# All eight groups of a mixture-of-experts layer sorted by expert, in units of 1, 2, 2, 2 and 1 groups

## The diff under test

The last unit is no longer dense: all five are routed, scattered and run block by block. The units are 1, 2, 2, 2 and 1 groups, with 15, 23, 23, 23 and 15 blocks: 99 where there were 84. The lanes e and o, their buffers and waits go, and the strings of all engines are new; TensorE's is shown. In it 84 letters g stood before, 68 ahead of the last u (the last step of attention on TensorE) and 16 behind it; now there are 99, 58 ahead and 41 behind. The first g stood behind 64 letters u and now stands behind 43 (there are 16 to a group). The twelve semaphores of the gates' steps on VectorE become one that counts, vsum waits for the vmean before it, and a gather reads a view cut to the unit's blocks. The last group's transpose of x2 no longer waits for the squares of the group before and the slots of the unit before.

```diff
-UNITS = (2, 2, 2, 1, 1)
+UNITS = (1, 2, 2, 2, 1)
 ORDER = {
-    "T": "appppaaapapapappaaqpppppamppmaupmauumaaumpaaqaumuumuqumuuauaquuuuqaamamuauamauauqamuhumuhuamqauhuuum"
-         "qahamuauhuaumqamaumauumuquauhuuqmhaumahuumuhaqmahuauuauaqraamamumumuuqauauuhuqmhamuahuaumauhqamauhau"
-         "umuxqggugudgdmxagumgumdqdhugudgmudaxuhagmgqdhdamuaguhudmudgxhaqguauudugadgdradgxamgadgmdqmduguudmxug"
-         "hgqadumuuguadghdqmdahadumxuuhuaqmguhuugumgqmdumuudmuxgqgdauauuguhdqgmdghdaxmaghgmdahdgmduhuudgxugdrg"
-         "dgdqdgxaugdgdgdgduuaxugdgqdagdmdmdumxuumggugdhdgxqmguguudhudgdgdmxqhggdmdgdgdhxumgdhgdgdgdruxugdugdg"
-         "dgdqxuguudgudgdddxgggdhdgxeegedeghdedgehdexhgeghedgededgodexgegedgedoegdededeoeeeeoeeoeeeoeeeoeo",
+    "T": "appppaaapapapappaaqpppppamppamuaumaaumappauaqmumuuaumqaumuuuaqaumuuaumqaamuaamuuahuqmuhuuamuahqmuhuu"
+         "amuahqauuuauaqramamuamumuuqhuumuahuamqhuxmuugaghuamqauhuuaumqamgmuadamuuguahqdxgmudhuuamughqamudhuug"
+         "mudahqaduaugxarugumamdmqgdamudaugudhuagxmqgduhgmduugduhdqamudauhuumqxugguahuagudadgamxamgqmgdauamuud"
+         "hguaqdmdgxuhgmuughuadqmahdgdmudguhuxaugqduaugudugdardgxamgdgmdqamdgdmuguxauhaugqdamgdhgdumuuduadqham"
+         "uxuuhuqmgguhuuaugqmdmudmuuxmugqguduuhugqdmghdmdghxumghgmdhdgdgduuxrgduqgdgdgduxuugdgdgdgduxgdgdgdddh"
+         "xgghdgdgxhgdhdgdhdggxrgdgddgdgxdgdgdgdgxdgdgdgdgxddggdgddxgggdgdxgdgdgdgdxgdgddgdgxdgdgdgdd",
...
-    BLOCKS = [(2 * n * N + E * 127) // 128 for n in UNITS[:LAST]] + [0]
+    BLOCKS = [(2 * n * N + E * 127) // 128 for n in UNITS]
...
-            if u == LAST:
-                return {
-                    "r": [(("choose",), "V")],
-                    "w": [(("score",), "G"), (("all weigh",), "V"), (("sexp",), "A"), (("all weigh2",), "V")],
-                    "e": [(("all " + part, e, f), "T" + ("A" if part == "gate" or f else "") +
-                           ("G" if part == "up" and f else "V")) for e in range(E) for f in range(FB)
-                          for part in ("gate", "up")],
-                    "o": [(("all down", e), "TV") for e in range(E)],
-                    "f": [(("stats", 0), "V"), (("rstd3", 0), "G"), (("finish", 0), "A"), (("store", 0), "S")],
-                }.get(letter, [])
...
-                    if g < GROUPS - 1:
-                        pe.wait_ge(*decay_out((g + 1) * HALVES + BEHIND))
-                    else:
-                        pe.wait_ge(*hidsq_out(g * G - 1))
-                        pe.wait_ge(*routed(LAST - 1, "slot"))
+                    pe.wait_ge(*decay_out(min((g + 1) * HALVES + BEHIND, GROUPS * HALVES - 1)))
...
-                    pe.matmul(banks[f][:], guw[:, e, s, cols], all_xT[:].rearrange("e b s -> e (b s)"), start=True, stop=True)\
-                        .then_inc((all_u if s else all_g).sem, 1)
...
-                    for i in range(G):
-                        for f in range(FB):
-                            ins = pe.matmul(all_y[:, i * D:(i + 1) * D], all_hid[e % 2][f][:, i * S:(i + 1) * S], dwT[:, e, f, :],
-                                            start=(f == 0), stop=(f == FB - 1))
-                    ins.then_inc(all_y_ps.sem, 1)
...
-                        pool.indirect_dma_start(t[:, k, :], None, ys_d[u % 2],
+                        pool.indirect_dma_start(t[:, k, :], None, ys_d[u % 2][0:BLOCKS[u] * 128, :],
```

More of the change, by code:

```diff
@@ new lines @@
+    "A": "aaaaapapppaapppppamppamuaumaaauaumppmuuumuanmuauumuaaumuuuanmaamuamuauhumuhuuamunhamuhuuamuahuauuuna"
+         "aamamumumuuhuumuahunwmahuxmuuagghuamuauuhunmamamuamuuaudgghdxgmudhuuamunghmuahuudmuadghauduagxuunmam"
+         "dgamdgamuduaugdhugxmgduhgmudugdunhdwamuduuhuaxmugugahuaundgadgmxamaggdmuamuuahdugfddmxuhggmuughuadnm"
+         "hdadumdughuxugagduuaugudngdadgxmgdgmdamdaumdguxuahguagwdmgdhguduumdundahumuuauhxmgguuuhungamdmudmuum"
+         "uxguguudhungdmghdfmdghxmughgmdfhdgdgduuxgdugdgdgduxuuwgdgdgdgdunxgdgdgdddhxgghdgdgxhgdhdgdhdggxgdgdd"
+         "fgdgxdgdgdgdwfxgdgdgdgdgxddggdgddxgggdgdxgdgdgdgdxgdgddfdggxdgdgdfgddf",
@@ new lines @@
+    "V": "vpappppaaaaapaqvqaaaqqaqqnavaqqnavqnaqnanahqqahnaqhqahnaqhqranrqanqanqqhavwhnaqqwanhhaqqgghanqvqnang"
+         "ahqqaghgnqqhanahgqhrqgrnaagqgqnganvghaqggqahgwgnqqhwnahqaqggahfngffganffnqqgavghaqgqaghhgqqnaghaghnq"
+         "gqgrgngargngaqgqnwaghgqgagqaghwnqqhanaqqhgghnfqgqffnfqqngfhgfqfghffqgghfanhgghrgrggqqgnggwwggggnggng"
+         "nhgghgghfgfhghfrggffggfffgfgrgfggwwgggggggggggggfggfgfffggffggfffgggfffff",
+    "G": "vcakkkavkaknakvknnkankakvwknsnsakssnkakvknnkankakwvsnsnksssaksssnkfkffafnvnkfkaknakvwnssnksssssksank"
+         "fffakfnfnkffffkfnwssssssssnnffffffffwfssfssfffffffffffffff",
@@ L52 @@
+    "S": "lclllbbbblxxxbbbblxbbbybbbybblbbybyxxxbbbbxbbybfbxbbybbxbbybbbbybbbbybxxyxbbbxbbbybfbxbbfybbxbbybbbb"
+         "ybbbbxxybyxbbbbxbybbbxbbybfbxbybbbfbybbbxxybbbyxbbbbxbbybbbbybfyfyf",
 }
@@ L365, in decoder_kernel @@
         gates_ps = stage("gates_ps")
[L366 to L371, removed]
+        fexp_out, fln_out = stage("fexp_out"), stage("fln_out")
+        gated = Steps(sem("gated"), "f fneg logf cumf arow arowhi amax arow2 amaxhi mrow amax2 maxrows0")
+        maxrows1_out, arows_out = stage("maxrows1_out"), stage("arows_out")
         am_ps, expm_out, expm_e_out = stage("am_ps"), stage("expm_out"), stage("expm_e_out")
@@ L606, in _ @@
             done(pool.memset(headmask[:], 0.0))
-            for lead in (0, HG):
+            for first in (0, HG):
                 done(pool.memset(head_in[:], 1.0))
-                done(pool.affine_select(out=head_in[:], in_=head_in[:], pattern=[[-DH, HG]], base=-DH * lead,
+                done(pool.affine_select(out=head_in[:], in_=head_in[:], pattern=[[-DH, HG]], base=-DH * first,
                                         channel_multiplier=1, compare_op=ALU.is_ge, fill=0.0))
-                done(pool.affine_select(out=head_in[:], in_=head_in[:], pattern=[[DH, HG]], base=DH * lead + DH - 1,
+                done(pool.affine_select(out=head_in[:], in_=head_in[:], pattern=[[DH, HG]], base=DH * first + DH - 1,
                                         channel_multiplier=-1, compare_op=ALU.is_ge, fill=0.0))
@@ L664, in ab @@
                 elif step == "spread":
-                    pool.wait_ge(*arow2_out(g))
+                    pool.wait_ge(*gated(g, "arow2"))
                     if g == 0:
@@ L751, in c @@
                     pool.tensor_tensor(nmr3[:], negmean3[:], rstd3[:], ALU.mult).then_inc(nmr3_out.sem, 1)
[L752 to L758, removed]
             walk("G", ab, c)
@@ L816, in ab @@
                     else:
-                        pe.wait_ge(*arow_out(g - 1))
+                        pe.wait_ge(*gated(g - 1, "arow"))
                     pe.wait_ge(*xT_sb(g))
@@ L862, in ab @@
                 elif step == "am":
-                    pe.wait_ge(*mrow_out(g))
+                    pe.wait_ge(*gated(g, "mrow"))
                     pe.matmul(psA[0][:, 0:GH], mrow[:], ident[0:GH, 0:GH], start=True, stop=True)\
@@ L869, in ab @@
                     if k == 0:
-                        pe.wait_ge(*maxrows0_out(g))
+                        pe.wait_ge(*gated(g, "maxrows0"))
                         pe.wait_ge(*arows_out(g))
                         pe.wait_ge(*maxrows1_out(g))
-                        pe.wait_ge(*arow_out(g))
+                        pe.wait_ge(*gated(g, "arow"))
                         if g >= 2:
@@ L1005, in c @@
                     ins.then_inc(y_ps.sem, 1)
[L1006 to L1014, removed]
-                        pe.wait_ge(*(all_up_out if f else all_hid0)(e - 1))
-                    else:
-                        pe.wait_ge(*u_out(GROUPS * HALVES - 2 + f))
-                    pe.matmul(banks[f][:], guw[:, e, s, cols], all_xT[:].rearrange("e b s -> e (b s)"), start=True, stop=True)\
-                        .then_inc((all_u if s else all_g).sem, 1)
-                elif step[0] == "all down":
-                    e = step[1]
-                    pe.wait_ge(*all_hid0(e))
-                    pe.wait_ge(*all_hid1(e))
-                    if e:
-                        pe.wait_ge(*all_acc(e - 1))
-                    else:
-                        pe.wait_ge(*hidsq_out(GROUPS * G - 1))
-                    for i in range(G):
-                        for f in range(FB):
-                            ins = pe.matmul(all_y[:, i * D:(i + 1) * D], all_hid[e % 2][f][:, i * S:(i + 1) * S], dwT[:, e, f, :],
-                                            start=(f == 0), stop=(f == FB - 1))
-                    ins.then_inc(all_y_ps.sem, 1)
             walk("T", ab, c, prep)
@@ L1093, in ab @@
                 elif step == "gates":
-                    act.wait_ge(*fneg_out(g))
+                    act.wait_ge(*gated(g, "fneg"))
                     act.activation(f_exp[:], f_neg[:], ACT.Exp).then_inc(fexp_out.sem, 1)
@@ L1097, in ab @@
                     if g:
-                        act.wait_ge(*logf_out(g - 1))
+                        act.wait_ge(*gated(g - 1, "logf"))
```

(90 more changed lines are left out.)

52 lines of the change are left out of this document (8 added, 44 removed).

## The computation

```python
gate_hidden = jnp.einsum('nh,erh->ner', x, W_A)              # 8 experts, r = 64
scores = jnp.sqrt(jnp.sum(gate_hidden * gate_hidden, axis=-1))
topk_scores, topk_idx = jax.lax.top_k(scores, 2)
topk_w = jax.nn.softmax(topk_scores, axis=-1)
w_full = jnp.sum(jax.nn.one_hot(topk_idx, 8) * topk_w[..., None], axis=1)
g = jnp.einsum('ner,efr->nef', gate_hidden, W_B)             # f = 256
up = jnp.einsum('nh,efh->nef', x, W_up)
y = jnp.einsum('nef,ehf->neh', jax.nn.silu(g) * up, W_down)
out = jnp.einsum('neh,ne->nh', y, w_full)
...
x = _layernorm(x + attn(x)); x = _layernorm(x + xattn(x, ctx, ctx)); x = _layernorm(x + ffn(x))
```

## The kernel as it stood

| | |
|---|---|
| median of three runs | 532.22 us (531.41 to 536.58) |
| profiled execution, its own time | 534.3 us |
| its span | 532.6 us |
| TensorE busy | 428.3 us (80%) |
| VectorE busy | 365.5 us (69%) |
| GpSimd busy | 296.5 us (56%) |
| ScalarE busy | 256.2 us (48%) |
| mean granted TensorE clock | 0.911 |
| TensorE matmul records, 140 to 180 us | 158, busy 29.39 us |
| TensorE matmul records, 180 to 220 us | 254, busy 36.20 us |
| all engines, 515 us to the end | TensorE 2.02, VectorE 3.03, ScalarE 1.88, GpSimd 2.82 us |

### Its profile

The page is one execution under the profiler, slowest core; times in us unless marked ns, Lnnn a source line. Parts: engine busy times, 40 slices in busy tenths (PEclk is TensorE's granted clock), DMA queues, the critical chain, the costliest instruction groups (busy, mean ns, idle before and its releaser), DMA issues. The chain is left out here.

```text
span 532.6 us, 9989 instructions
## 1 busy us (share of the span) xinstructions
PE 428.3 (80%) x2803; PEld 302.8 (57%) x2830; DVE 365.5 (69%) x1132; ACT 256.2 (48%) x682; POOL 296.5 (56%) x347
## 2 busy tenths in 40 slices
PE   4877768776696699989897998887969879699870
PEld 3555435343453357757674677775758666477450
DVE  2534586687767757688867889857677757764851
ACT  1346645645552565565555557363545435443321
POOL 7332264455458764336885885587763657721731
PEclk9867978999886799999998998997998999889996
DMA  8950100101004014413434353453544565221100
GB/s 198 265 142 0 41 0 1 40 2 39 2 0 149 31 60 154 145 62 113 135 105 125 128 156 124 154 186 121 190 148 150 198 197 176 87 98 36 39 20 21
DMA packets 62117, 53.77 MB, mean 101 GB/s; under 512 B 6752, under 2 KB 49008, under 8 KB 62064
## 3 DMA queue, kind: packets, MB, share of 16 engines
q1 hardware_dynamic: 58480, 45.78, 27.1%
q0 software_dynamic: 3584, 7.35, 5.0%
HBM read 16.80 MB, written 14.29 MB: 58 GB/s over the span
## 5 line engine op out<-in xcount | busy, mean ns | idle before, releaser
L986 PE MATMUL psG<-xsT,expert_w 128*128 128x128 f32 x672 | 96.5, 289 | 13.3 <-ACT xsT L1163 4.7
L986 PEld LDWEIGHTS psG<-xsT,expert_w 128*128 128x128 f32 x672 | 85.7, 198 | 29.5 <-issue 12.8
L1002 PE MATMUL psT<-dwT,hidden_rows 128*128 x336 | 56.8, 294 | 7.3 <-ACT chunk_rows L1177 5.8
L689 POOL TENSOR_TENSOR hrstd<-hvar,minushalf 128x16 f32<-128x16 f32 x16 | 46.6, 2914 | 26.7 <-DVE hvar L1372 26.6
L1170 ACT ACTIVATE hidden_rows<-psG 128x256 f32<-128x256 f32 x84 | 32.2, 384 | 60.0 <-PE psG L986 59.8
L1002 PEld LDWEIGHTS psT<-dwT,hidden_rows 128*128 128x128 f32 x336 | 48.6, 202 | 21.6 <-issue 20.3
L1352 DVE SCALAR_TENSOR_TENSOR cmat<-psB,decay 128x512 f32<-128x512 f32 x64 | 42.8, 684 | 18.7 <-PE psB L902 10.5
L680 POOL TENSOR_TENSOR qmask<-x1T,headmask 128x512 f32<-128x512 f32 x32 | 33.5, 1049 | 39.0 <-PE psB L902 35.9
L1110 ACT ACTIVATE decay<-psM 128x512 f32<-128x512 f32 x64 | 38.3, 598 | 32.2 <-PE psM L887 24.1
L1583 DVE SCALAR_TENSOR_TENSOR hidden_rows<-hidden_rows,psG 128x256 f32<-128x256 f32 x84 | 34.6, 412 | 20.8 <-ACT hidden_rows L1170 20.5
L887 PE MATMUL psM<-decay_x,decay_w 128*128 128x512 f32 x64 | 41.0, 640 | 5.2 <-POOL decay_x L504 1.8
(11 more groups left out here) (259 smaller groups left out, 982.8 us busy)
## 6 DMA issues: line engine op xcount, KB each, us to landing
expert_w<-guw SPq DMA_DIRECT2D x84, 256.0 KB, 2.4
chunk_rows<-xs_d SPq DMA_DIRECT2D x18, 256.0 KB, 2.8
ys_d<-chunk_rows SPq DMA_DIRECT2D x18, 256.0 KB, 2.9
xs_d<-zeros SPq DMA_DIRECT2D x10, 256.0 KB, 3.5
xin<-in_x SPq DMA_DIRECT2D x8, 256.0 KB, 3.2
cin<-in_ctx SPq DMA_DIRECT2D x8, 256.0 KB, 3.5
out<-y_out SPq DMA_DIRECT2D x8, 256.0 KB, 2.3
chunk_rows<-in_L_ffn_W_down SPq DMA_DIRECT2D x1, 1024.0 KB, 6.2
```

The source lines that it names most:

```text
L689: pool.tensor_tensor(hrstd[:, heads], hvar[:, heads], minushalf[:, 0:2 * H], ALU.pow)\
L986: ins = pe.matmul(psG[n % 2][:, c0:c0 + S], expert_w[n % AHEAD][:, s, f * 128:(f + 1) * 128], xsT[j % 2][:, i, :], start=True, stop=True)
L1002: ins = pe.matmul(psT[:, 0:128], hid[n % 2][:, f * S:(f + 1) * S], dwT[:, bass.ds(e, 1), f, :].rearrange("f a d -> f (a d)"), start=(f == ...
```

## On the chip

Slower: a run takes 0.80% more time than it did.

Over 20 runs each, the changed kernel took 538.47 us (535.37 to 547.15) and the kernel before 534.49 us. The ratio is 1.0080, with a 95% interval of 1.0055 to 1.0105: slower by 0.8%, where 521 us was the likeliest. The profiled execution of the changed kernel spans 539.1 us, 6.5 us more than the 532.6 us of before. Its own time, 540.93 us, is 2.5 us above the median, while that of the kernel before, 534.3 us, lies at its median: so some 2 us of the 6.5 are scatter between executions.

What follows compares the result with a forecast made beforehand. TensorE's mix of attention and sorted blocks paces the kernel up to the last attention step, the remaining experts' work after it: 411 + 73 + 8 + 30 = 522 us; 521 us likeliest, range 508 to 535.

Steps and rivals of the forecast that it cites:

- The blocks behind the last attention step: After attention's last step on TensorE: 41 sorted blocks at 1.79 us, 73 us, plus 8 us for scores, routing and reloads.
- The lead ahead: Up to attention's last step on TensorE: ten blocks fewer at 1.74 us bring it forward by 17 us, to about 411.
- The rival in the prediction: Ahead, attention's VectorE and GpSimd chain holds: ten blocks save 4 us, end paid in full, 536 us; no chance of its own.
- The tail: Behind the last multiplication: uncovered store, eight gathers, landing, combination, statistics, finish and output, 30 us where 14 stood.

## Review

### Why the prediction was wrong

**The blocks behind the last attention step: the step that failed.** The prediction gave the 41 sorted blocks that stand behind it 1.79 us each, 73 us, and 8 us for the last group's scores and routing, 81 us in all. They took 113.3 us, 2.76 us a block with everything in the stretch counted. TensorE alone was busy for 83.2 us of it, so the forecast had left nothing for waits, and TensorE was idle for 30.1 us. The 1.79 us were the distance of two blocks inside one chunk of four, in a place where attention's matmuls filled the step to the next chunk. Inside a chunk the changed kernel's blocks were no slower, 1.67 us each, but the step to the next chunk took 3.32 us. Behind the last attention step nothing fills such waits any more: the dense group had done so in the kernel before (13.6 us idle in 89.9), and the all-sorted kernel has only one chain of blocks (30.1 us idle in 113.3).

This is the main cause of the measured outcome. A lead of 25.5 us at the last attention step was lost again: 23.4 us in the stretch behind it, of which 16.5 us are more idle time and 6.9 us more busy time of TensorE, and the rest in a tail of store, gathers and combining that nothing covers. The blocks wait on what they share and on what stands in front of them.

What they wait for was shown in part by taking it away. With PSUM banks of their own for the chunk transposes, placed two blocks earlier, the kernel took 534.97 us, 1.0007 (0.9974 to 1.0040) of the kernel before and not 1.0080. With the combining and output steps of finished groups moved behind the blocks as well, it took 528.09 us, 0.9873 (0.9832 to 0.9914): the stretch fell from 113.3 to 102.0 us, while the tail grew from 22.4 to 24.6. Moved later alone, with the shared bank kept, the same steps gave 535.87 us, 1.0034 (0.9981 to 1.0087), which isn't told apart from no gain. So both repairs are worth 2.1%, more than the whole loss of 0.8%. They explain 11 of the 32 us by which the stretch missed its forecast. The rest wasn't isolated. Its largest piece in the trace is at 411 to 424 us. GpSimd's string has 16 scatters, 1.26 us apart, and then a normalisation step of the last group's attention. VectorE waits 4.22 us for that step with a block's step behind it in its string, and TensorE waits 4.47 us for that block.

**Not the DMA traffic.** The copies of expert weights make the DMA engines' share in this stretch 0.54 where it was 0.30. With the copies left out from block 60 on, the share fell to 0.30 and the traffic from 173 to 84 GB/s, and the stretch still took 111.7 us and the kernel 537.14 us, 1.0055 (1.0015 to 1.0096) of the kernel before.

**The sorted last group only as it was ordered, and not the new units.** With the last group sorted on the old units the kernel took 551.05 us, ratio 1.0299: its 15 blocks had nothing in front of them to hide scatter and reload. On the new units with a dense last group it took 532.97 us, 0.9956 (0.9895 to 1.0017), in the better of two orders that were tried: no loss shown by the units, and faster than the 1.0080 (1.0055 to 1.0105) of the sorted last group as the change orders it. With both repairs the sorted form took 528.09 us. Up to the last store the two are even, though, 528.9 us dense and 528.8 us sorted in the profiled executions. What parts them behind it is GpSimd's closing drain, which ends the dense kernel's span 5.0 us later.

**The lead ahead: right in its mechanism, too small.** Ten blocks at 1.74 us (1.76 by the prediction's own rounded terms) were to bring the last attention step forward by 17 us, to 411. It came to 403.4, by 25.5 us, and to between 399.7 and 405.1 in other runs with the same order ahead of it. TensorE's busy time ahead of it fell by 17.3 us, as worked out. The other 8.2 us are idle time filled: with a first unit of one group, blocks run while attention alone had left TensorE waiting (between 60 and 180 us it was busy 95.90 us and not 88.39). The rival in the prediction named 536 us, which is near the measured time, but by a mechanism that did not happen: there the ten blocks were to save 4 us. Its number is near by luck.

**The tail: right in its parts, too large in its sizes.** Store, eight gathers, combining and finish were put at 30 us behind the last multiplication, and took 22.4 where 13.8 stood. From the chain of the kernel after (start, us, step):

```profile
517.06 2.06 DMA ys_d<-chunk_rows
519.12 0.27 issue
519.39 1.01 POOL y_rows L709
...
528.20 2.49 DMA y_rows<-ys_d,pos_hi
530.71 0.36 DVE x L1466
...
535.58 0.77 ACT y_out L1112 x2
```

From the last multiplication to the first gather pass 2.7 us where 4 were put down. The eight gathers, the landing of the last and the way to its combination take 11.3 us (519.4 to 530.7) where 14 were, because only the last batch is combined behind them. From the last combination to the end it is 8.4 us (530.7 to 539.1) where 12 were. Those 12 us were taken from the end of the kernel before as work, and 5.0 of them were the wait for GpSimd's closing drain of 9.47 us, which starts at 522.9 us there and ends 5.0 us after the store is done. In the kernel after it is 4.25 us long and covered. From the last gather's start to the combination that waits for it the row has 2.49 us. The Trainium skill's page "DMA: Bandwidth & Descriptors", section "Anatomy of one DMA — SWDGE (gpsimd) path", puts a GpSimd DMA at about 2.0 us plus its bytes over 436 GB/s, which would be 2.15 us for the 64 KB of one gather by estimate; the trace has 0.34 us more, and no run here has another size to part the fixed share from the rest.

**The clock.** The prediction priced no change of clock. Behind holes of 6.5 us (411 to 417.5) and 4.0 us (456 to 460) in which TensorE was nearly idle, its granted clock was 0.50, 1.2 GHz, for some 6 us each time, and the gate and up multiplications of two blocks took 3.78 us where two others took 2.02. By the Trainium skill's page "TensorE: Matmul & The Clock Gate", section "Part 1: The HAM clock gate (the "warmup" mystery)", the array runs at half rate by default and activity releases it; at these two holes the trace agrees. A third slow stretch, from 472.7 to 476.5 us at 0.55, came with no such hole ahead of it, and a wait of 1.77 us at 505 us left the clock at 1.00. So both long holes were paid for again behind themselves. By estimate the clock is the smaller part: with only the combining and output steps moved later the same 563 matmul records were busy 79.52 us at a clock of 0.95, and 83.20 us in the changed kernel at 0.91, which makes 3.7 us.

### What to carry to other kernels

A price per block read in the middle of a kernel, where two independent streams fill each other's waits, isn't the price of the same work once one stream has ended: price the end of the kernel by the chain of one unit and its neighbours, or leave independent work in it, as the dense group was here. When work is moved behind the last independent stream, look at two things first: what it shares from one piece to the next (here one PSUM bank for transposes and down projections, while two others had become free), and which steps of finished work stand in front of it in each engine's fixed order.

### What the runs showed that I had not expected

The two repairs may be worth more together than the sum of each: 0.7% and 0.5% alone, 2.1% together, an excess of 0.9% give or take 0.8% by estimate from the four intervals. With the banks parted and the transposes two blocks earlier, the blocks ran at 1.70 us instead of 2.08 and overtook the gathers of the unit before, so that VectorE then stood 3.04 us for one gather and TensorE 6.18 us; taking away one wait exposed the other. And halving the DMA traffic of the last stretch, from 173 to 84 GB/s, made it only 1.6 us of 113 shorter.

GpSimd's closing drain was 9.47 us long in the kernel before and in the two kernels with a dense last group on the new units, and ended the span; in the kernel after and with both repairs it was 4.25 us and over before the last store had landed, and 3.59 us with the last group sorted on the old units. All kernels with a dense last group have it long and all sorted ones short; what makes it long wasn't tried. It is worth 5.0 us to the change, which nobody had planned: up to the last store the changed kernel is 11.5 us later than the kernel before (538.9 and 527.4), and the 5.0 us are also most of the 7 us by which the sorted kernel with both repairs beats it.
